# Twelve slabs of the expert layer, with a table of their own, run between the routing of the last streams

## What was changed

- Once the first streams are ranked (`EARLY`), VectorE makes a table of the first 12 slabs, full ones only, from the rows of the streams so far. Their rows are loaded and their scales made while the last streams are still in the graph layer. The other 144 slabs get their table later.
- The 12 slabs run behind the graph layer's last slot; the routing of the last streams, their ranks and both halves of the other table are put between them. The loop over the other slabs starts with a fresh pipeline.
- The experts' weights come in earlier and are folded at slots 10 to 13, two a slot, with per-expert matrices from ScalarE, which also copies the result; before, VectorE combined one a slot from slot 13.
- The transposes of the slabs use one PSUM buffer instead of two. The outputs of the first slabs have buffers of their own, and GpSimd stores them behind the last scatter.
- ScalarE makes the variances of the second graph layer's inputs, each plus epsilon, in the last of the 30 steps; VectorE did it before.

The diff, cut to its core:

```diff
...
+    EARLY = 5
+    assert ((EARLY + 1) * 8 * P - PAIRS * (SLAB - 1)) // SLAB >= EACH
...
-        HALF = [P, SLABS - P]
-        psT = [psum[:, j, 0:4 * HALF[j]].rearrange("p (v j) -> p v j", v=4) for j in range(2)]
+        HALF = [P, SLABS - EACH - P]
+        psE = psum[:, 6, TILES * NE:TILES * NE + 3 * EACH].rearrange("p (v j) -> p v j", v=3)
+        psT = [psum[:, 6, 0:4 * HALF[j]].rearrange("p (v j) -> p v j", v=4) for j in range(2)]
...
+                if j == 5:
+
+                    sp.wait_ge(x3_ready, 5)
+                    sp.dma_start(w1_all[:, :, 0:H], E_W1.rearrange("e p h -> p e h")).then_inc(experts_in[0], 16)
+                    sp.dma_start(w1_all[:, :, H:WB], E_b2.partition_broadcast(P)).then_inc(pads_b2_in, 16)
+                    sp.wait_ge(x3_ready, 6)
+                    sp.dma_start(b1_rows, E_b1).then_inc(experts_in[2], 16)
...
-            sp.wait_ge(x3_ready, 14)
...
             def load_rows(n):
-                if n >= EACH:
-                    m = n - EACH
-                    sp.wait_ge(y_stored[m % 4], 16 * (m // 4 + 1))
+                m = n - EACH
+                if n >= 2 * EACH:
+                    sp.wait_ge(y_stored[m % 4], 16 * (m // 4 - 1 + m % 4 // 3))
+                elif n >= EACH:
+                    sp.wait_ge(y_ready, m + 1)
                 at = sp.value_load(slab_row[0:1, n:n + 1], min_val=0, max_val=PAIRS * REGION)
                 sp.dma_start(rows_in[n % EACH], sorted_rows[bass.ds(at, SLAB), :]).then_inc(slab_in[n % EACH], 16)
...
+            sp.wait_ge(tables_ready, 1)
+            for h in range(2):
+                sp.wait_ge(scattered[h], 16 * (EARLY + 1) * TILES // 2)
+            sp.wait_ge(mix_psum, 13)
+            for n in range(FIRST_ROWS):
+                load_rows(n)
+            sp.wait_ge(w1_scaled, NE)
+            sp.wait_ge(pads_b2_in, 16 * 3)
+            for n in range(4):
+                load_weights(n)
+            sp.wait_ge(x3_ready, 13)
+            for n in range(FIRST_ROWS, EACH):
+                load_rows(n)
+            for n in range(4, EACH):
+                load_weights(n)
+
 
             AHEAD = 3
-            sp.wait_ge(tables_ready, 1)
-            sp.wait_ge(pads_in, 16 * 2)
+            sp.wait_ge(tables_ready, 2)
+            load_weights(EACH)
             for h in range(2):
                 sp.wait_ge(scattered[h], 16 * STREAMS * TILES // 2)
-            for n in range(4 + AHEAD):
+            for n in range(EACH, EACH + AHEAD + 1):
                 load_rows(n)
...
+            def scale_first(rows, first):
+                n = rows.shape[1]
+                for q in range(first, first + n):
+                    pool.wait_ge(slab_in[q], 16)
+                nc.gpsimd.tensor_tensor(store_at_first[:, first:first + n], rows[:, :, TOKEN].bitcast(I32),
+                                        slab_skip[:, first:first + n], ALU.add).then_inc(store_known, n)
+                nc.gpsimd.tensor_tensor(row_scales[:, first:first + n], rows[:, :, VAR], minus_half[:, 0:n], ALU.pow
+                                        ).then_inc(scale_pow, n)
+
...
                     scatter(m, range(TILES // 2 * h, TILES // 2 * (h + 1)))
+                if m == 9:
+                    for rows in row_groups:
+                        scale_first(rows, 0 if rows is row_groups[0] else FIRST_ROWS)
...
             def store(n):
+                at, rows = (store_at_first, y_first[n]) if n < EACH else (store_at, y_out[n % 4])
                 pool.wait_ge(store_known, n + 1)
                 pool.wait_ge(y_ready, n + 1)
                 nc.gpsimd.indirect_dma_start(
-                    out=out_rows, in_=y_out[n % 4], in_offset=None,
-                    out_offset=bass.IndirectOffsetOnAxis(ap=store_at[n % EACH][:, :].bitcast(U32), axis=0),
-                    bounds_check=TOKENS - 1, oob_is_err=False).then_inc(y_stored[n % 4], 16)
+                    out=out_rows, in_=rows, in_offset=None,
+                    out_offset=bass.IndirectOffsetOnAxis(ap=at[:, n % EACH:n % EACH + 1].bitcast(U32), axis=0),
+                    bounds_check=TOKENS - 1, oob_is_err=False
+                ).then_inc(first_stored if 4 <= n < EACH - 1 else y_stored[n % 4], 16)
...
                         dve.wait_ge(x2_ready, k + 1)
+                        if k >= 4:
+                            dve.wait_ge(x2_var_ready, k - 3)
                         statistics(x1_stats[k % 4], resid[k]).then_inc(x2_stats_done, 1)
-                        dve.wait_ge(x2_stats_done, k + 1)
-                        variance(x_var[k], x1_stats[k % 4]).then_inc(x2_var_ready, 1)
...
+            def best(s, k):
...
+            def choose(s):
...
+                    old, new = slab_ends[at], slab_ends[1 - at]
+                    table(nc.vector.tensor_tensor(new[:, LEAD:], old[:, LEAD:], old[:, LEAD - reach:LEAD + PAIRS - reach],
+                                                  ALU.add))
+                    reach, at = 2 * reach, 1 - at
+                assert at == 1
+
...
+            def first_slabs():
+                count_slabs(0.5 / SLAB - 0.5)
+                nc.vector.tensor_scalar(slab_ends[0][:, LEAD:], steps, -float(1 << 23), None, ALU.add)
+                table(nc.vector.tensor_scalar(steps, steps, -float(1 << 23), None, ALU.add))
+                sum_up()
+                ends, first = slab_ends[1][:, LEAD:], slab_ends[0]
+                table(nc.vector.tensor_tensor(past[:, 0, :], ends, slab_j[:, 0:1].to_broadcast([P, PAIRS]), ALU.is_le))
+                nc.vector.tensor_scalar(first[:, LEAD:], ends, float(EACH), None, ALU.min)
+                table(nc.vector.tensor_tensor(past_steps[:, 0, 0:4, :], pair_steps[:, 0:4, :],
+                                              past[:, 0, :].unsqueeze(1).to_broadcast([P, 4, PAIRS]), ALU.mult))
+                nc.vector.tensor_tensor(taken[:, 0:PAIRS], first[:, LEAD:], first[:, LEAD - 1:LEAD + PAIRS - 1],
+                                        ALU.subtract)
+                table(nc.vector.tensor_reduce(slab_is[:, 0, 0:4], past_steps[:, 0, 0:4, :], AX.X, ALU.add))
+                nc.vector.tensor_copy(slab_has[:, 0, 1:2], slab_is[:, 0, 2:3])
+                table(nc.vector.tensor_tensor(slab_from[:, 0:1], slab_j[:, 0:1], slab_is[:, 0, 1:2], ALU.subtract))
+                nc.vector.tensor_scalar(slab_has[:, 0, 2:3], slab_is[:, 0, 3:4], float(COUPLES[0][1]), None, ALU.add)
+                table(nc.vector.tensor_scalar(slab_from[:, 0:1], slab_from[:, 0:1], float(SLAB), float(SLAB), ALU.mult,
+                                              ALU.add))
+                table(nc.vector.scalar_tensor_tensor(slab_has[:, 0, 0:1], slab_is[:, 0, 0:1], float(REGION),
+                                                     slab_from[:, 0:1], ALU.mult, ALU.add))
+                table(nc.vector.tensor_tensor(diag_first, ident[:, 0:EACH].unsqueeze(1).to_broadcast([P, 3, EACH]),
+                                              slab_has[:, 0, 0:3].unsqueeze(2).to_broadcast([P, 3, EACH]), ALU.mult))
+                table_marks["first"] = table_at[0]
+
...
+            def other_slabs():
+                nc.vector.tensor_scalar(part_of[:, :], slab_j[:, 0:1], 1.0 / P, None, ALU.mult)
+                nc.vector.tensor_tensor(pair_steps[:, 4, 0:PAIRS - 1], pair_end[:, 1:PAIRS], pair_end[:, 0:PAIRS - 1],
+                                        ALU.subtract)
+                count_slabs(0.5 - 0.5 / SLAB)
+                table(nc.vector.tensor_scalar(steps, steps, -float(1 << 23), None, ALU.add))
+                nc.vector.tensor_tensor(slab_ends[0][:, LEAD:], steps, taken[:, 0:PAIRS], ALU.subtract)
+
+                table(nc.vector.tensor_tensor(steps, steps, taken[:, 1:PAIRS + 1], ALU.subtract))
+                sum_up()
+
...
+                if h == 0:
+                    table(last)
+                    table_marks["half"] = table_at[0]
+                else:
+                    last.then_inc(tables_ready, 1)
+
+            def route(s):
+                best(s, 0)
+                best(s, 1)
+                choose(s)
...
                 c, f, a, n = in_flight(k, PLACE_LAG, X3_LAG, ROUTE_LAG, X3_LAG + 1)
                 if f is not None:
                     finish_rows(f)
                     row_variances(f)
...
+                if k == TABLE_FROM:
+                    first_slabs()
...
-            def finish(i, o, again=True):
-                rows, out_at = rows_in[o % EACH], y_out[o % 4]
+            def finish(i, o):
+                rows, out_at = rows_in[o % EACH], y_out[o % 4] if not_first(i) else y_first[o]
                 for x in range(2):
                     dve.wait_ge(y_psum, i * (2 * EACH) + (2 * o + x + 1))
                     nc.vector.tensor_tensor(y_sum[x], psY[x], w1_in_use[(2 * o + x) % 8][:, H:WB], ALU.add
                                             ).then_inc(y_biased, 1)
-                    if x == 0 and again:
-                        dve.wait_ge(y_stored[o % 4], i * (4 * EACH) + 16 * (o // 4))
```

(157 more changed lines are left out.)

261 lines of the change are left out of this document (125 added, 136 removed).

## The program it belongs to

```python
# x: 128 batches x 128 tokens x 128 channels; adj: 128 x 128 x 128
x = x + L0_gnn(layernorm(x), adj)          # attention-like graph layer
x = x + L0_ffn(layernorm(x))               # 30 steps: h + 0.01 tanh h, silu, layer norm, 128x128 product
x = x + L1_gnn(layernorm(x), adj)          # relu(f @ W[:d] + (A @ f) @ W[d:] + bias)
x = x + L1_ffn(layernorm(x))               # mixture of experts, below

def L1_ffn(xt):                            # 16384 tokens, E = 8 experts, H = 512
    logits = xt @ Wr + br
    top_p, top_idx = top_k(softmax(logits), 2)
    weights = top_p / top_p.sum(-1)
    xn = (xt - mean) * rsqrt(var + 1e-5)
    xe = xn * ln_g[e] + ln_b[e]
    h = gelu(xe @ W1[e] + b1[e])
    y[e] = h @ W2[e] + b2[e]
    return sum over the two chosen experts of weights * y[e]
```

## Baseline

| | |
|---|---|
| time, median of 3 runs | 2567.94 us (2564.3 to 2568.42) |
| profiled execution, its own time | 2567.86 us |
| its span | 2566.1 us |
| PE busy | 2408.3 us (94%) |
| PE weight loads busy | 2324.6 us (91%) |
| DVE busy | 2085.6 us (81%) |
| POOL busy | 2023.6 us (79%) |
| ACT busy | 1866.2 us (73%) |

### Its profile

One profiled execution on the slowest core, in us unless ns is written; L12 is line 12 of the kernel. 1 busy time (PEld: TensorE's weight loads), 2 busy tenths in 40 slices (PEclk: granted clock), 3 DMA queues, 4 the chain that ended last, 5 costly groups with the idle time before them and its releaser, 6 DMA issues.

```text
span 2566.1 us, 61446 instructions
## 1 busy us (share of the span) xinstructions
PE 2408.3 (94%) x19950; PEld 2324.6 (91%) x19951; DVE 2085.6 (81%) x5808; ACT 1866.2 (73%) x2280; POOL 2023.6 (79%) x1733
## 2 busy tenths in 40 slices
PE   6929999999999999999999999998883999999998
PEld 6829999999999999999999999988762999999998
DVE  7999999999999999999999999986563444444443
ACT  3879999999999999999999999744330333333333
POOL 5879999999999999999999999984555444444443
PEclk9969999999999999999999999998885999999999
DMA  9200000000000000000000000023122565555554
GB/s 256 74 0 1 0 0 0 0 0 0 0 0 0 0 0 0 0 0 0 0 0 0 0 0 0 12 45 103 37 72 83 211 217 212 210 214 215 212 211 149
DMA packets 124120, 162.43 MB, mean 63 GB/s; under 512 B 14526, under 2 KB 77146, under 8 KB 124032
## 3 DMA queue, kind: packets, MB, share of 16 engines
q1 hardware_dynamic: 113792, 141.64, 16.5%
q0 software_dynamic: 9088, 17.14, 2.0%
q10 hardware_dynamic: 1152, 2.62, 0.3%
HBM read 36.35 MB, written 24.58 MB: 24 GB/s over the span
## 4 chain that ended last, share of the span: by engine, by line
DVE 58%; PE 30%; issue 6%; another core or an unknown queue 3%; ACT 2%; ACTq 0%; SPq 0%; DMA 0%; DVEq 0%; POOL 0%; POOLq 0%
DVE pair_stats L605 25%; DVE state L689 19%; PE psum L1287 11%; PE psum L1296 11%; DVE state L670 7%; PE psum L1119 3%; PE psum L1109 2%; DVE it_vars L609 1%; DVE x_stats L605 1%; ACT state L984 1%; PE psum L1277 1%; DVE resid L716 1%; DVE state L685 1%; PE psum L1246 1%
## 5 line engine op out<-in xcount | busy, mean ns | idle before, releaser
L1119 PEld LDWEIGHTS psum<-w_ffn,turned 128*128 128x128 f32 x7680 | 1009.7, 192 | 36.1
L1119 PE MATMUL psum<-w_ffn,turned 128*128 128x128 f32 x7680 | 1013.2, 275 | 0.0
L510 POOL TENSOR_TENSOR it_rstd<-it_vars,minus_half 128x8 f32<-128x8 f32 x480 | 785.6, 1637 | 0.0
L513 POOL TENSOR_TENSOR state<-state,it_rstd 128x768 f32<-128x768 f32 x480 | 708.1, 1475 | 37.6
L605 DVE BATCH_NORM_STATS2 pair_stats<-state 128x6 f32<-128x256 f32 x1920 | 685.0, 416 | 0.0
L1109 PE MATMUL psum<-ident,state 128*128 128x128 f32 x4352 | 601.1, 282 | 64.8 <-DVE state L685 44.4
L689 DVE SCALAR_TENSOR_TENSOR state<-state,psum 128x1024 f32<-128x1024 f32 x464 | 560.4, 1208 | 0.6 <-ACT state L976 0.4
L1109 PEld LDWEIGHTS psum<-ident,state 128*128 128x128 f32 x4352 | 480.3, 143 | 84.1 <-issue 66.4
L969 ACT COPY turned<-psum 128x1024 f32<-128x1024 f32 x480 | 485.8, 1012 | 79.0 <-PE psum L1109 41.6
L979 ACT ACTIVATE state<-state 128x1024 f32<-128x1024 f32 x480 | 512.7, 1068 | 29.1 <-DVE state L685 9.1
L976 ACT ACTIVATE state<-psum 128x1024 f32<-128x1024 f32 x464 | 480.9, 1036 | 0.0
(11 more groups left out here) (207 smaller groups left out, 1850.9 us busy)
## 6 DMA issues: line engine op xcount, KB each, us to landing
adjT<-resid SPq DMA_DIRECT2D x304, 320.0 KB, 2.4
adjT<-sorted_rows SPq DMA_DIRECT2D x156, 66.5 KB, 1.9
resid<-in_x_dram SPq DMA_DIRECT2D x16, 512.0 KB, 7.3
state<-in_adj_dram SPq DMA_DIRECT2D x16, 512.0 KB, 7.3
adjT_dram<-adjT SPq DMA_DIRECT2D x7, 512.0 KB, 4.6
adjT<-adjT_dram SPq DMA_DIRECT2D x7, 512.0 KB, 3.5
adjT<-resid ACTq DMA_DIRECT2D x8, 320.0 KB, 3.1
out_dram<-resid,store_at POOLq DMA_INDIRECT x156, 2.7
```

Source lines behind the costliest of these rows:

```text
L510: nc.gpsimd.tensor_tensor(it_rstd[s % 8][:, :], it_vars[s % 4][:, :], minus_half[:, 0:TILES], ALU.pow).then_inc(it_pow, 1)
L513: nc.gpsimd.tensor_tensor(values[s][:, 0:POOL_TILES, :], values[s][:, 0:POOL_TILES, :], wide(it_rstd[s % 8][:, 0:POOL_TILES]), ALU.mult).t ...
L1119: last = nc.tensor.matmul(dst[:, t, :], stationary(t), moving(t), start=bias is None and m == 0, stop=m == len(terms) - 1, skip_group_chec ...
```

## A guess before measuring

The prediction took TensorE to bound the kernel, except in the idle hole before the last stage. Its terms, -44 + 7 + 3 + 2 - 2 = -34 us, gave 2533 us, with a range of 2520 to 2548.

## Timing with the edit

The edit hardly moved the run time (+0.27%).

| | before | after |
|---|---|---|
| median | 2566.12 us (2563.26 to 2569.99, 20 runs) | 2573.53 us (2568.71 to 2577.19, 20 runs) |
| ratio | | 1.0027 (95% interval 1.0020 to 1.0034) |
| span of the profiled execution | 2566.1 us | 2571.9 us |
| PE busy | 2408.3 us | 2426.2 us |

The change made the kernel 0.27% slower, about 7 us. The forecast was 34 us faster.

What follows compares the result with a forecast made beforehand.

Steps and rivals of the forecast that it cites:

- The hole itself: Before the last stage, 1930 to 1980 us: TensorE idle 40.2 us; twelve slabs, 44.4 us of work, fill it, returning about 44.
- the stalls of the filled hole: Among the twelve slabs: VectorE's routing and table work, in blocks of dependent steps, stalls TensorE and takes back 7 us.
- The strongest other way: VectorE's chain and GpSimd's scatters delay the last scatter over 40 us, slab 13 waits; about 2575 us; slower: chance 0.03.
- The pause between slabs 12 and 13: Pipeline empties and refills between slabs 12 and 13; with ranks and tables TensorE still makes, it costs 3 us.
- the first table and the earlier folding of the weights: In the layer before the slabs: extra table work for VectorE, and folding where TensorE is busier, cost 2 us.
- The variances on ScalarE: Giving the variances to ScalarE returns about 2 us.

## Review

### Why the prediction was wrong

**The main cause.** The twelve slabs were put exactly where GpSimd makes its last 32 scatters, and a long unbroken burst of scatters brings TensorE, VectorE and ScalarE to a halt together. In the changed kernel the twelve slabs took 80.9 us from the first transpose to the end of the last product. With the last four streams' scatters held back until the slabs were done, and nothing else changed, they took 48.2 us. With 14 of them beside the slabs in groups of four, about 13 us apart, they took 51.8 us. So 32.7 us of the section are the work of the bursts, nearly as much as the 34 us that the forecast promised. Behind the last router product 13.0 us were still won. The graph layer ahead of it became 17.6 us longer, and that turned the small gain into a loss.

**The hole itself was read rightly.** The forecast found TensorE idle for 40 of the 50 us from 1930 to 1980 and had twelve slabs, 44 us of TensorE's work, fill this hole. They do: from the last router product (the start of the last stream's) to the first slab's product it was 57.4 us before and is 5.5 us after, 51.9 us less, even more than the 44 us of the sum. Part of that is work which moved ahead: the last fold of the weights ran in this hole before, at 1930 to 1934 us.

**The step that failed: the stalls of the filled hole, put at 7 us.** They measured 36.5 us: the slabs took 80.9 us for 44.4 us of work. The bursts made 32.7 of them; with the scatters held back 3.8 us were left, ranks and tables among them. The prediction took TensorE's idle time for time in which it could work at full rate, and looked for obstacles only in VectorE's program. VectorE's 37 us of routing, tables and sums in 44 us of slabs was no obstacle: with the scatters away TensorE waited 0.7 us for it. The obstacle was GpSimd, an engine that hands these slabs nothing until they are stored. The prediction named it only as a delay for the thirteenth slab. Before the change its scatters ran beside an idle TensorE, where a halt costs little. The sign of it was in the trace of the kernel before already: waits of PE put down to "issue" in the second graph layer, one or two matmuls at a time 0.4 to 1 us apart within one sum, beginning some 8 us into a stream's burst of 8 scatters (burst from 1762.2 us, single matmuls from 1770.7 to 1773.5 us) and gone when the burst was over:

```profile
1762.20 0.96 POOL L555 DMA_INDIRECT sorted_rows<-state,slot  x1 [4.60 <-issue]
1770.71 0.66 PE L1109 MATMUL psum<-ident,state 128*128 128x128 f32 x2 [0.46 <-issue]
1772.14 0.57 PE L1119 MATMUL psum<-w_mix,turned 128*128 128x128 f32 x1 [0.37 <-issue]
1773.53 3.16 PE L1119 MATMUL psum<-w_mix,turned 128*128 128x128 f32 x14 [0.82 <-issue]
```

VectorE's table of the slabs showed it too: between some of its small dependent steps of 0.2 us stood waits of 0.5 to 1.8 us beside the scatters (1949 to 1961 us), and none in the stretch of the changed kernel where the engines ran free (1985.7 to 1988.1 us).

**The strongest other way was half right.** It said that the last scatter might come over 40 us later, that the thirteenth slab would wait for it, and that the time would be about 2575 us. The last scatter issued at 1965.9 us before and at 2001.5 us after, 35.6 us later, and the time was 2573.53 us. But it was not VectorE's load that delayed the scatters: the ranks of the last streams wait behind slabs that are themselves halted by the scatters of the streams before. Nor did the thirteenth slab wait for the last scatter in the end. The halts also hold the table of the other slabs until 2018 us, and the rows are loaded only from 2021 us on. The thirteenth slab's first product came at 2028.4 us, against 2025.6 in the kernel before. That the time is near the 2575 us of this rival is in part luck, for 17.6 us of it come from the graph layer.

**The pause between slabs 12 and 13, put at 3 us together with ranks and tables, was about right:** PE ends slab 12 at 2024.5 us and starts slab 13's product at 2028.4 us, and then runs some products at half clock.

**The graph layer, put at 2 us for the first table and the earlier folding of the weights, costs 17.6 us** from the first router product to the last (200.9 us before, 218.5 after; an unchanged graph layer in another profile took 198.8). This is the second term that was mis-sized. TensorE's folding sums, packed two a slot into slots 10 to 13, are about 5 of the 17.6 us: cut to 8 columns they give back 6 us in the changed kernel and 1 us in the one before, each known to about 3 us. In the profiles the stretch in which they lie grew by 12 us (48.9 to 61.0), and by 3 with the sums cut (52.0), but then the rest of the stage was longer. So some 12 us are open. The first table, the loads of rows and weights, which now come in this stage, and another position of the bursts against TensorE's products all lie in it, and none was tried alone.

**The variances on ScalarE, put at 2 us of gain, brought nothing that can be measured.** The graph layer's first router product starts between 1720.5 and 1723.0 us in the profiles of both kinds of kernel. VectorE has less to do in the last step (42.7 us busy of 50 from 1650 to 1700, after 49.0), but GpSimd is busy 49 of 50 us there either way, so it probably sets the pace; no run tries this.

**What the other arrangements give.** Nothing that was tried lets the slabs run at their full rate without moving scatters behind them. Held back, the scatters cost about 40 us behind slabs of 48 us (2588.88 us in all). In groups, 18 of them stay over (2573.52 us). In bursts they stop the slabs (2573.53 us). From the last router product to the thirteenth slab's first product it took 105.3, 89.8 and 89.1 us, against 102.1 in the kernel before. So pacing freed the slabs but won nothing over the bursts, and in all three the time is above the 2565 to 2566 us of the kernel before. Whether groups closer together would win was not tried.

### What to carry to other kernels

An idle stretch of one engine is worth filling only by what the engines busy beside it let through: look at what they do in it, and search the trace for places where the same kinds of work already overlap. A wait that the profile puts down to "issue", in the middle of a product that waits for nothing, is such a sign, the more so when several engines resume at the same moment. If indirect transfers must run beside compute, short groups with pauses (5 us of every 13 here) cost little, while 20 us without a pause stopped everything. But a pause also delays what waits for the transfers: here the two came to the same time. And when work moves into an earlier stage, price that stage anew; here it gave back more than the filled hole had won.

### What the runs showed of the hardware

- A burst of back-to-back indirect scatters from GpSimd (128 rows of 532 bytes, one each 1.26 us) halts TensorE, VectorE and ScalarE some 6 to 10 us after it begins (burst from 1940.9, gap of TensorE from 1950.8; burst from 1980.6 with a break until 1983.8, gap from 1989.6), and until 2 to 4 us after its last issue (1960.8 to 1963.5, 2002.5 to 2005.9). The DMA queues are not full in this time: they move 49 GB/s from 1944 to 1964 us, against 213 GB/s beside a TensorE that is never idle.
- It is not bound to unrolled code: additional scatters beside the slabs' loop, at 87 us of GpSimd's time in 125, brought the same gaps within products.
- What is withheld from the engines was not found. That several stop between instructions without waits, after going on for some us, looks like their supply of instructions, but this was only argued, and two readings speak against it. The transfers of the trace's instruction queues in these gaps landed before the gap was over (one at 1950 to 1951 us, the gap until 1957.2). And beside the loop these queues moved only 5 packets of 8 KB in 125 us, against 6 in the same stretch of the kernel before, which has no gap there, and still the gaps came. The Trainium skill, "SBUF — State Buffer", section "Who interferes with whom", says that "DMA never contends with a compute engine"; the same section of the Trainium skill says that an operation of VectorE can starve GpSimd of the port time in which it makes a DMA's descriptors. The runs show an effect in the other direction, 80.9 us against 48.2 for the same instructions, so either the rule does not cover these transfers or the halt does not come through the memory's ports.
- A second price of a gap is the clock. From 1989 to 2007 us, where TensorE was busy only 7.3 of 18 us, the granted clock averaged 0.57 of full speed, so it stood mostly at the lower of its two levels, 1.2 GHz (0.5), and products behind the gap took 1.9 to 2.1 us in place of 1.06.
